# Heads normalised in place through a partition shuffle, and the second layer's first scores moved into the first layer's experts

## The chip, the cores and the metric

One Trainium2 chip, all 8 cores, each running the same program on its own 2 of the 16 images. The metric is device time in microseconds (us) of the slowest core. There are no collectives.

## The reference, cut to what matters

An image of 96 channels and 16x16 pixels passes a row-wise LSTM convolution, a spatial map, and then, as 256 tokens of 96 features, two layers of attention and mixture of experts. The part that the change touches is the end of the attention:

```
weights = softmax(where(causal, q k^T * scale, -inf))     # 6 heads of 16 features
ctx     = weights @ v                                     # per head, then side by side: [256, 96]
t       = t + ctx @ Wo + bo
t       = t + sum_e gate_e * (gelu(ln(t) W1_e + b1_e) W2_e + b2_e)   # 4 experts, the best 2 weighted
```

Both layers have this form; the second takes the first one's tokens through another layer norm.

## The kernel before, in words

Each engine has its own instruction stream, written out by hand, with semaphores between them; no planner orders anything, so the order of the calls is the order of the work. A core holds two images, b = 0 and 1. Each owns four of the eight PSUM banks (`own_bank(b, k)`), and the two are staggered so that one image's attention lies beside the other's.

The LSTM stage (rows 0 to 15, L560 its recurrent products) and the spatial map come first, until about 54 us. In a layer l, for one image:

- tokens are normalised (DVE: `norm_stats` L1081 to L1088, POOL: `rstd` L308, DVE: `norm_apply` L1093), transposed on TensorE (`transpose_tokens` L656), rounded by ScalarE (`round_tokens` L419) and split into a high and a low part on VectorE (`split_tokens` L1099), so that a product is three passes in the rounded format;
- `project_qk` (L667 to L671) makes queries and keys of a pair of heads, `round_qk` (ACT, L428) and `split_qk` (DVE, L1104) split them, `scores` (L697 to L706) makes the scores of a pair, `reduce_scores` (DVE, L1111) their block maxima, `make_shift` (L1118, L1119) a shift of them, `transpose_shift` (L715) and `copy_shift` (ACT, L439) turn it, `shifted_scores` (L733 to L741) makes the transposed, shifted scores, `exp` (ACT, L443) the unnormalised weights, and `causal` (POOL, L314 and L316) zeroes what lies behind the diagonal;
- `weighted_values` (L752) multiplies them with the values of three heads at a time (group g = 0 or 1). The values of a head carry a column of ones, so a head fills a block of 32 partitions: 16 of weighted values, 1 of the sum of the weights, 15 of zeros;
- ACT copies that to SBUF (`copy_pv`, L448), TensorE turns it (`transpose_pv`, L762), DVE takes the reciprocal of the 12 sums of a token (L1124) and multiplies (L1128), TensorE turns it back (`transpose_heads`, L768), ACT copies (`copy_heads`, L453), and TensorE projects (`project_heads`, L774);
- DVE adds the result to the tokens (L1135), the second layer norm follows, then `keep_warm` products on idle data (L527), and the experts: 12 slices i of 128 hidden features, `expert_hidden` (L798 to L802), `gelu` (ACT, L460), `expert_out` (L813, L817), and `add_expert` (DVE, L1190) after each third slice. Expert e takes the PSUM bank of expert e - 2, so it waits for that one's `add_expert`.

The order around the change: image 0's attention ends in `project_heads(l, 0)`, TensorE's next call after `shifted_scores(l, 1, 2)`. Image 1's head transposes and projection lie at slices 1, 2 and 4 of image 0's experts. At slices 5 to 11 of image 1's experts in the first layer, the second layer's tokens of image 0 are transposed, projected and its first two pairs of scores made; the third pair and `project_v` follow the last slice. VectorE has the same work written in its own order, with pieces of weight splitting (`low_part`, L965) between.

The SP queue issues the seven weight transfers at the start and the two stores at the end, nothing between.

Of the kernel before, what the change touches and what calls it, by code (L numbers as in the profile page):

```python
# [6 lines left out]
F32 = mybir.dt.float32  # L7
# [64 lines left out]
def build(nc, x_d, lstm_d, const_d, vecs_d, att_d, ffn_d, out_d):  # L72
    ctx = ExitStack()
    with ctx:
# [18 lines left out]
        def part(blob, at, name, rows=slice(None)):  # L93
# [71 lines left out]
        pv_sb = sb("pv_sb", [TR, B, NG, T])  # L165
        wait_carrier = sb("wait_carrier", [128, B * NH])
        den = sb("den", [128, B, NG * TB, NT])
        heads = sb("heads", [128, B, TB, C])
        heads_T = sb("heads_T", [C + 1, B, T])
# [23 lines left out]
        att_loaded = [sem(f"att_loaded{l}") for l in range(LAYERS)]  # L193
        ffn_loaded = [sem(f"ffn_loaded{l}") for l in range(LAYERS)]
# [19 lines left out]
        st_mm, exp_done, causal_done, pv_mm, pv_copied, pvT_mm = (sems(n) for n in (  # L214
            "st_mm", "exp_done", "causal_done", "pv_mm", "pv_copied", "pvT_mm"))
        den_done, heads_done, headsT_mm, headsT_copied, proj_mm, att_added = (sems(n) for n in (
            "den_done", "heads_done", "headsT_mm", "headsT_copied", "proj_mm", "att_added"))
# [33 lines left out]
        TOK = GATE = 0  # L251
        V = PV = 2
        QK = (1, 2, 3)
        SCORES = ((0, 1), (2, 3), (0, 1))
        SHIFT = HEADS = 3
# [5 lines left out]
        def _(sp):  # L261
# [6 lines left out]

            for b in range(B):
                sp.wait_ge(outT_copied, b + 1)  # L270
                sp.dma_start(out_d[b], out_sb[:, b, :]).then_inc(stored, 16)
# [3 lines left out]
        def _(pool):  # L275
            nc.gpsimd.memset(zero_gf[0:G1, :, :], 0.0).then_inc(hid_zeroed, 1)
            pool.wait_ge(hid_zeroed, 1)
            for n, (ap, value) in enumerate(((table_out[:], 0.0), (half_neg[:], -0.5), (xh[C:ROWS, :].bitcast(F32), 1.0),
                              (xl[C:ROWS, :].bitcast(F32), 0.0), (ones_r[:].bitcast(F32), 1.0), (ones[:], 1.0),
                              (heads_T[C:C + 1, :, :], 1.0), (euler[:], float(np.e)), (shift[:], 0.0), (mask_t[:].bitcast(F32), 0.0), (mask_t[0:1, 1, 0:G1 - 1].bitcast(F32), 1.0),  # L280
                              (mask_t[G1:G1 + 1, 1, 0:G1 - 1].bitcast(F32), 1.0),
                              (mask_s[G1:, 1, G1 - 1:].bitcast(F32), MASKED), (vals[:, :, :, D + 1:VD], 0.0))):
# [4 lines left out]
            nc.gpsimd.memset(vals[:, :, :, D:D + 1], 1.0).then_inc(vals_set, 1)  # L287
# [56 lines left out]
        def _(act):  # L344
# [101 lines left out]
            def copy_pv(l, b):  # L446
                act.wait_ge(pv_mm[b], NG * (l + 1))
                nc.scalar.activation(pv_sb[:, b, :, :].rearrange("p g t -> p (g t)"), own_bank(b, PV)[0:TR, :], ACT.Copy  # L448
                                     ).then_inc(pv_copied[b], 1)

            def copy_heads(l, b):
                act.wait_ge(headsT_mm[b], l + 1)
                nc.scalar.activation(heads_T[0:C, b, :], own_bank(b, HEADS)[0:C, 0:T], ACT.Copy).then_inc(headsT_copied[b], 1)  # L453

# [12 lines left out]
            for l in range(LAYERS):  # L467
# [7 lines left out]
                else:  # L475
                    copy_shift(l, 0)
                    exp(l, 0, 0)
                    exp(l, 0, 1)
# [8 lines left out]
                copy_pv(l, 0)  # L487
                copy_shift(l, 1)
                for h in range(NH):
                    exp(l, 1, h)  # L490
                    if h == 3:
                        copy_heads(l, 0)
# [3 lines left out]
                for i in range(NI):  # L496
                    gelu(l, 0, i)
                    if i == 0:
                        copy_pv(l, 1)
                    if i == 3:  # L500
                        copy_heads(l, 1)
                    if i == 10:
                        round_tokens(2 * l + 1, 1)
                for i in range(NI):
                    gelu(l, 1, i)
                    if l + 1 < LAYERS:

                        if i == 6:
                            round_tokens(2 * l + 2, 0)
                        if i in (8, 9, 10):  # L510
                            round_qk(l + 1, 0, i - 8)
                if l + 1 < LAYERS:
                    load_table(2 * l + 3, ACT.Exp)
                    copy_v(l + 1, 0)
                    round_tokens(2 * l + 2, 1)
# [5 lines left out]
        def _(pe):  # L521
# [222 lines left out]
            def weighted_values(l, b, g):  # L744

                pe.wait_ge(causal_done[b], NH * l + NT * (g + 1))
                if g == 0:
                    pe.wait_ge(exp_done[b], NH * l + 3)
                for k in range(TB):
                    for j in range(NT):  # L750
                        h = NT * g + j
                        last = mm(own_bank(b, PV)[VD * j:VD * (j + 1), g * T + k * HALF:(g + 1) * T], vals[:, TB * b + k, h, :],  # L752
# [3 lines left out]
            def transpose_pv(l, b):  # L756
                pe.wait_ge(pv_copied[b], l + 1)
# [647 lines left out]
```

## Time and profile before

| | us |
|---|---|
| three runs: lowest, median, highest | 172.23, 174.5, 175.27 |
| the profiled execution, its own time | 171.97 |
| its span (slowest core, first to last instruction) | 170.3 |
| spans of the eight cores | 167.1 to 170.3 |
| TensorE busy in the span | 145.9 (86%) |
| VectorE busy | 92.9 (55%) |
| ScalarE busy | 82.5 (48%) |
| GpSimd busy | 32.3 (19%) |

The profiled execution lies 1.67 us above its own span (launch and end) and 2.5 us below the median of the three runs. Matmul ends are modelled, so a busy TensorE is not TensorE at its peak. The granted clock of TensorE is a share of 2.4 GHz: 1.0 is the full one, 0.5 is 1.2 GHz.

### The profile page before, as it was taken

What the parts mean: (1) busy time and instruction counts of PE and PEld (TensorE: products, weight loads), DVE (VectorE), ACT (ScalarE), POOL (GpSimd) and SP (SyncE); (2) the same over time, 40 slices, a digit from 0 to 9 for tenths busy, and PEclk for the clock granted to TensorE, in tenths of its full rate; (3) what the DMA queues carried; (4) which work ended last, traced back from release to release, by engine and by line L of the source; (5) the groups of instructions that cost most, each with busy time, mean ns of one, the idle gap of its engine ahead of it and who ended that gap; (6) DMA issues with size and microseconds to landing.
All of it is one profiled execution on the core that took longest, in us unless ns stands there. A gap on an engine that the chain in (4) does not pass through costs nothing.

```text
span 170.3 us, 3598 instructions; the slowest of 8 cores (167.1 to 170.3 us)
## 1 busy us (share of the span) xinstructions
PE 145.9 (86%) x1365; PEld 119.6 (70%) x1365; DVE 92.9 (55%) x363; ACT 82.5 (48%) x222; POOL 32.3 (19%) x85
## 2 busy tenths in 40 slices
PE   6376867989994989887999999986989879999992
PEld 4366666866662977454699998975776547989991
DVE  2277778565657488924067578367145342842521
ACT  3135664554553645473434455652662734453541
POOL 7330000000013002535301060001240353013000
PEclk9999999999998799999569999995579999999999
DMA  4999800000000000000000000000000000000001
GB/s 123 251 306 327 305 7 2 4 0 4 0 0 2 4 0 0 2 4 0 0 0 4 0 0 2 4 0 2 0 0 4 0 0 0 4 0 0 0 4 46
DMA packets 1377, 6.00 MB, mean 35 GB/s; under 512 B 176, under 2 KB 400, under 8 KB 1104
## 3 DMA queue, kind: packets, MB, share of 16 engines
q1 hardware_dynamic: 1200, 5.54, 10.2%
q10 hardware_dynamic: 160, 0.23, 0.6%
q8 instruction: 11, 0.18, 0.4%
q14 instruction: 6, 0.05, 0.1%
HBM read 5.57 MB, written 0.20 MB: 34 GB/s over the span
## 4 chain that ended last, share of the span: by engine, by line
PE 63%; DVE 17%; ACT 6%; DMA 4%; issue 3%; POOL 3%; DVEq 0%; SPq 0%
PE psum L817 13%; DMA lstm_w<-in_lstm 4%; PE psum L798 4%; PE psum L560 4%; PE psum L802 3%; PE psum L799 3%; PE psum L752 3%; PE psum L667 3%; PE psum L588 3%; PE psum L813 2%; ACT probs_T L443 2%; PE psum L563 2%; PE psum L671 2%; PE psum L668 2%; DVE blk_max L1111 2%
## 5 line engine op out<-in xcount | busy, mean ns | idle before, releaser
L460 ACT ACTIVATE act_h<-psum,ffn_w 128x256 f32<-128x256 f32 x48 | 22.6, 473 | 23.2 <-PE psum L802 23.1
L817 PE MATMUL psum<-ffn_w,act_h 128*128 128x96 f32 x192 | 30.1, 284 | 0.0
L817 PEld LDWEIGHTS psum<-ffn_w,act_h 128*128 128x128 f32 x192 | 25.8, 196 | 1.8 <-issue 0.2
L798 PE MATMUL psum<-xh,w_high 128*128 128x256 f32 x48 | 17.8, 371 | 0.2
L560 PE MATMUL psum<-hid,lstm_w 112*48 112x32 f32 x120 | 10.4, 270 | 7.2 <-DVE hid L1040 6.1
L560 PEld LDWEIGHTS psum<-hid,lstm_w 112*48 112x48 f32 x120 | 8.5, 184 | 11.1 <-DVE hid L1038 9.3
L1104 DVE TENSOR_TENSOR qk_split<-psum,neg_high 112x512 fp32r<-112x512 f32 x12 | 8.2, 689 | 11.4 <-ACT neg_high L428 11.4
L802 PE MATMUL psum<-xl,w_high 128*128 128x256 f32 x48 | 14.0, 292 | 0.0
L799 PE MATMUL psum<-xh,w_low 128*128 128x256 f32 x48 | 13.7, 286 | 0.0
L428 ACT ACTIVATE neg_high<-psum,const 112x256 fp32r<-112x256 f32 x24 | 9.9, 471 | 7.1 <-PE psum L671 7.1
L308 POOL TENSOR_TENSOR ln_rstd<-ln_var,half_neg 128x2 f32<-128x2 f32 x8 | 6.0, 744 | 35.5 <-DVE ln_var L1088 35.3
L1111 DVE TENSOR_REDUCE blk_max<-psum 128x6 f32<-128x768 f32 x12 | 11.3, 953 | 2.5 <-PE psum L706 2.5
L544 PE MATMUL psum<-image,lstm_w 96*48 96x32 f32 x128 | 11.1, 268 | 1.7 <-DVE lstm_w L932 1.7
L1190 DVE SCALAR_TENSOR_TENSOR tok<-psum,gate,tok 128x96 f32<-128x96 f32 x28 | 7.6, 312 | 9.0 <-PE psum L817 8.8
L443 ACT ACTIVATE probs_T<-psum 128x384 f32<-128x384 f32 x24 | 10.2, 499 | 3.7 <-PE psum L741 3.7
L544 PEld LDWEIGHTS psum<-image,lstm_w 96*48 96x48 f32 x128 | 9.6, 194 | 2.5 <-DVE lstm_w L932 2.5
L546 PE MATMUL psum<-image,lstm_w 96*48 96x30 f32 x128 | 11.0, 266 | 0.0
L370 ACT ACTIVATE zero_gf<-psum 112x32 f32<-112x32 f32 x16 | 3.2, 198 | 15.5 <-PE psum L563 11.8
L798 PEld LDWEIGHTS psum<-xh,w_high 128*128 128x128 f32 x48 | 9.6, 199 | 1.6 <-issue 1.6
L314 POOL TENSOR_TENSOR wait_carrier<-half_neg 128x1 f32<-128x1 f32 x24 | 4.6, 192 | 30.8 <-ACT probs_T L443 30.8
L563 PE MATMUL psum<-hid,lstm_w 112*48 112x32 f32 x120 | 10.4, 268 | 0.0
L316 POOL TENSOR_SCALAR_AFFINE_SELECT probs_T<-probs_T 128x256 f32<-128x256 f32 x24 | 10.3, 429 | 0.0
(170 smaller groups left out, 344.5 us busy)
## 6 DMA issues: line engine op xcount, KB each, us to landing
ffn_w<-in_ffn SPq DMA_DIRECT2D x2, 1544.0 KB, 16.4
att_w<-in_att SPq DMA_DIRECT2D x2, 432.0 KB, 12.5
const<-in_const SPq DMA_DIRECT2D x1, 761.5 KB, 8.7
lstm_w<-in_lstm SPq DMA_DIRECT2D x1, 252.4 KB, 7.3
lstm_w<-in_lstm SPq DMA_DIRECT2D x1, 252.0 KB, 4.9
image<-in_x ACTq DMA_DIRECT2D x1, 192.0 KB, 5.2
out<-out_sb SPq DMA_DIRECT2D x2, 96.0 KB, 1.8
vecs<-in_vecs ACTq DMA_DIRECT2D x1, 34.0 KB, 7.1
```

The lines of the kernel that those rows point to most:

```text
L316: nc.gpsimd.affine_select(out=blocks, in_=blocks, compare_op=ALU.is_ge, fill=0.0, base=0, pattern=[[0, 2], [1, HALF]], channel_multiplier= ...
L443: nc.scalar.activation(probs_T[:, b, h, :], own_bank(b, SCORES[h // 2][h % 2])[:, 0:3 * HALF], ACT.Exp, scale=QK_SCALE[l]).then_inc(exp_do ...
L460: nc.scalar.activation(act_h[:, b, i % 3, :], own_bank(b, HIDDEN[i % 2])[:, 0:T], ACT.Gelu, bias=part(ffn_w[l], FFN_AT, "b1")[:, i:i + 1]) ...
L544: mm(gate_out(r, q), wi[:, 1, q, :], x, start=True, stop=False, skip_group_check=True)
L546: last = mm(gate_out(r, q)[:, :, 1:W], wi[:, 0, q, :], x[:, :, 0:W - 1], start=False, stop=False, skip_group_check=True)
L560: mm(gate_out(r, q), ws[:, 1, q, :], hid[:, r, :, 2:W + 2], start=False, stop=False, skip_group_check=True)
L563: last = mm(gate_out(r, q), ws[:, 0, q, :], hid[:, r, :, 0:W], start=False, stop=True, skip_group_check=True)
L798: mm(out, w1_high[l][:, w], xh[:, cols], start=True, stop=False)
L799: mm(out, w1_low[l][:, w], xh[:, cols], start=False, stop=False)
L802: mm(out, w1_high[l][:, w], xl[:, cols], start=False, stop=True).then_inc(h_mm[b], 1)
L817: last = mm(out[:, t, :], act_h[:, b, i % 3, t * HALF:(t + 1) * HALF], part(ffn_w[l], FFN_AT, "w2")[:, i * C:(i + 1) * C], start=False, st ...
L1111: nc.vector.tensor_reduce(blk_max[:, b, 2 * j:2 * j + 2, :], pair, AX.X, ALU.max).then_inc(s_max[b], 1)
```

## The change

Four things change.

**The heads.** The turn to tokens and back is gone: no `copy_pv`, `transpose_pv`, `transpose_heads` and `copy_heads`. For each group of three heads VectorE copies the block of 96 partitions and 256 tokens from PSUM to SBUF through a partition shuffle, in which every partition of a block of 32 receives partition 16 of it, the sum of the weights; takes the reciprocal of all 96x256; and multiplies the block in PSUM with it. The result is still features by tokens, which is what the projection needs as its stationary side.

**The projection.** It becomes two accumulated products for each tile of tokens, one for each group, with rows of `Wo` laid out to match the blocks of 32 (`wo_rows`), the bias row at the place of the sum. Eight small transfers on the SP queue, after GpSimd has zeroed the tile, load it. The result lies in bank 0 and not 3, the two groups' weighted values in banks 2 and 3 and not both in 2. Image 1's projection moves from slice 4 to slice 2.

**The start of layer 0.** `scores(0, 0, 0)` goes ahead of `project_qk(0, 1, 0)`, and the third `split_qk` ahead of the first `reduce_scores`.

**The turn of the layers.** In image 1's experts of layer 0, everything for the second layer is one slice earlier; the third pair of scores goes to slice 10 and `project_v` to slice 11; all three `reduce_scores` and `make_shift` go ahead of the last `add_expert`. Behind the last slice TensorE turns the shift and makes the first shifted scores before it turns image 1's tokens. Two `low_part` pieces move later. There are 3 more `keep_warm` products ahead of the experts of either layer, and 4 new ones at the turn.

```diff
-            def copy_pv(l, b):
-                act.wait_ge(pv_mm[b], NG * (l + 1))
...
-            def copy_heads(l, b):
...
             def weighted_values(l, b, g):
                 pe.wait_ge(causal_done[b], NH * l + NT * (g + 1))
-                if g == 0:
-                    pe.wait_ge(exp_done[b], NH * l + 3)
+                pe.wait_ge(exp_done[b], NH * l + 3 + g)
...
-            def transpose_pv(l, b):
...
-            def transpose_heads(l, b):
...
-            def project_heads(l, b):
-                pe.wait_ge(headsT_copied[b], l + 1)
-                for t in range(TB):
-                    last = mm(own_bank(b, HEADS)[:, t * C:(t + 1) * C], heads_T[:, b, t * HALF:(t + 1) * HALF],
-                              part(att_w[l], ATT_AT, "wo", slice(0, C + 1)), start=True, stop=True)
+            def project_heads(l, b):
+                pe.wait_ge(wo_loaded[l], 16 * (NT + 1))
+                pe.wait_ge(exp_done[b], NH * l + 5)
+                out = own_bank(b, HEADS)
+                for g in range(NG):
+                    pe.wait_ge(heads_done[b], NG * l + g + 1)
+                    for t in range(TB):
+                        last = mm(out[:, t * C:(t + 1) * C], heads[:, b, g, t * HALF:(t + 1) * HALF], wo_rows[l][:, g, :],
+                                  start=g == 0 and t == 0, stop=g == NG - 1, skip_group_check=True)
                 last.then_inc(proj_mm[b], 1)
...
             def normalise_heads(l, b):
-                dve.wait_ge(pvT_mm[b], l + 1)
-                pv = own_bank(b, HEADS)[:, 0:NG * TB * TR].rearrange("p (k j d) -> p k j d", k=NG * TB, j=NT)
-                nc.vector.reciprocal(den[:, b, :, :], pv[:, :, :, D]).then_inc(den_done[b], 1)
...
                 for g in range(NG):
+                    e, total = 2 * (NG * l + g), den[:, b, g, :]
+                    pv = own_bank(b, PV[g])[0:TR, 0:T]
+                    dve.wait_ge(pv_mm[b], NG * l + g + 1)
+                    nc.vector.stream_shuffle(total, pv, [D] * 32).then_inc(den_step[b], 1)
+                    dve.wait_ge(den_step[b], e + 1)
+                    nc.vector.reciprocal(total, total).then_inc(den_step[b], 1)
+                    dve.wait_ge(den_step[b], e + 2)
+                    tt(heads[:, b, g, :], pv, total, ALU.mult).then_inc(heads_done[b], 1)
...
                 project_heads(l, 0)
                 weighted_values(l, 1, 0)
-                keep_warm(HIDDEN[1], 4)
+                keep_warm(HIDDEN[1], 7)
...
-                        if i == 5:
+                        if i == 4:
                             transpose_tokens(2 * l + 2, 0)
                             pe.wait_ge(w_split, ATT_SPLIT[l + 1])
-                        if i in (7, 8, 9):
-                            project_qk(l + 1, 0, i - 7)
-                        if i in (10, 11):
-                            scores(l + 1, 0, i - 10)
+                        if i in (5, 6, 7):
+                            project_qk(l + 1, 0, i - 5)
+                        if i in (8, 9, 10):
+                            scores(l + 1, 0, i - 8)
+                        if i == 11:
+                            project_v(l + 1, 0)
...
                 if l + 1 < LAYERS:
-                    scores(l + 1, 0, 2)
-                    project_v(l + 1, 0)
+                    transpose_shift(l + 1, 0)
+                    shifted_scores(l + 1, 0, 0)
+                    keep_warm(NBANKS + HIDDEN[1], 4)
                     transpose_tokens(2 * l + 2, 1)
...
                 add_expert(l, 1, 1)
                 if l + 1 < LAYERS:
-                    for j in range(NJ):
-                        split_qk(l + 1, 0, j)
+                    split_qk(l + 1, 0, 1)
+                    reduce_scores(l + 1, 0, 0)
+                    split_qk(l + 1, 0, 2)
                 add_expert(l, 1, 2)
                 if l + 1 < LAYERS:
-                    reduce_scores(l + 1, 0, 0)
+                    reduce_scores(l + 1, 0, 1)
+                    reduce_scores(l + 1, 0, 2)
+                    make_shift(l + 1, 0)
                 add_expert(l, 1, 3)
                 if l + 1 < LAYERS:
                     next_norm_stats(l, 1)
-                    reduce_scores(l + 1, 0, 1)
+                    low_part(1, 1, 3)
                     norm_apply(first + 2, 1)
-                    reduce_scores(l + 1, 0, 2)
-                    make_shift(l + 1, 0)
```

## Rows read from the trace of the kernel before

**Rows 1.** The page: busy time, granted clock by slices, chain by engine.
```profile
PE 145.9 (86%) x1365; PEld 119.6 (70%) x1365; DVE 92.9 (55%) x363; ACT 82.5 (48%) x222; POOL 32.3 (19%) x85
PEclk9999999999998799999569999995579999999999
PE 63%; DVE 17%; ACT 6%; DMA 4%; issue 3%; POOL 3%; DVEq 0%; SPq 0%
```

**Rows 2.** Chain of waits, layer 0, image 0's heads: start us, us, what.
```profile
70.55 0.89 PE psum L752 x12
71.46 0.60 ACT pv_sb L448
72.10 0.55 PE psum L762 x4
73.30 1.63 ACT probs_T L443 x4
74.93 0.27 ACT heads_T L453
75.24 0.70 PE psum L774 x4
78.92 0.42 PE psum L656 x2
```

**Rows 3.** VectorE by form: shapes, count, busy us, mean ns, idle before.
```profile
L1104 DVE TENSOR_TENSOR qk_split<-psum,neg_high 112x512 fp32r<-112x512 f32 x12 | 8.2, 689 | 11.4 <-ACT neg_high L428 11.4
L1099 DVE TENSOR_TENSOR xl<-psum,xh 96x256 fp32r<-96x256 f32 x8 | 3.3, 418 | 3.4 <-ACT xh L419 3.3
L940 DVE DVE_READ_ACCUMULATOR refl_prod<-refl,vecs 32x1 f32 x16 | 1.1, 70 | 0.0
L1124 DVE RECIPROCAL den<-psum 128x12 f32<-128x12 f32 x4 | 0.9, 233 | 9.6 <-PE psum L762 9.6
L1160 DVE RECIPROCAL g_sum<-g_sum 128x2 f32<-128x2 f32 x4 | 0.7, 166 | 0.1
L1170 DVE SCALAR_TENSOR_TENSOR g_kept<-g_rank,g_prob 128x8 f32<-128x8 f32 x4 | 0.7, 167 | 0.1
L992 DVE RECIPROCAL refl_coef<-refl_coef 32x16 f32<-32x16 f32 x1 | 0.2, 241 | 0.0
```

**Rows 4.** Timeline, layer 0: start us, us, engine, line, idle before.
```profile
60.49 1.28 DVE L1104 TENSOR_TENSOR qk_split<-psum,neg_high 112x512 fp32r<-112x512 f32 x2
61.23 0.33 PE L697 MATMUL psum<-qk_split 48*128 48x128 f32 x2 [0.76 <-DVE qk_split L1104]
71.14 1.13 DVE L980 SCALAR_TENSOR_TENSOR b_split<-b_high,const,ffn_w 2x384 fp32r<-2x384 f32 x2
```

**Rows 5.** Chain of waits, image 0's experts, both layers.
```profile
85.70 0.64 PE psum L762 x4
87.83 0.43 PE psum L768 x2
143.43 0.35 PE psum L762 x4
144.61 0.42 PE psum L768 x2
```

**Rows 6.** Timeline of VectorE, the end of the gate differences, both layers.
```profile
81.45 0.17 DVE L1155 TENSOR_TENSOR g_diff<-psum,g_max 128x8 f32<-128x8 f32 x1
140.98 0.17 DVE L1155 TENSOR_TENSOR g_diff<-psum,g_max 128x8 f32<-128x8 f32 x1
```

**Rows 7.** Chain of waits, the turn of the layers to image 0's second projection.
```profile
113.23 0.63 PE psum L817 x4
115.44 0.87 DVE blk_max L1111
117.87 0.45 PE psum L656 x2
126.56 0.70 DVE qk_split L1104
134.78 0.70 PE psum L774 x4
```

**Rows 8.** Stages: us, busy us (count) of each engine, clock, DMA.
```profile
84.00:86.00 2.00, 2.00 (x10) 1.76 (x10) 0.00 (x0) 0.65 (x2) 0.00 (x0) 0.50 0.00 0
122.00:124.00 2.00, 2.00 (x12) 1.67 (x11) 0.69 (x1) 1.52 (x4) 0.57 (x3) 0.50 0.00 0
```

More of the change, by code:

```diff
@@ L164, in build @@
         probs_T = sb("probs_T", [128, B, NH, 3 * HALF])
-        pv_sb = sb("pv_sb", [TR, B, NG, T])
         wait_carrier = sb("wait_carrier", [128, B * NH])
-        den = sb("den", [128, B, NG * TB, NT])
-        heads = sb("heads", [128, B, TB, C])
-        heads_T = sb("heads_T", [C + 1, B, T])
+        den = sb("den", [TR, B, NG, T])
+        heads = sb("heads", [TR, B, NG, T])
+        wo_rows = [sb(f"wo_rows{l}", [TR, NG, C]) for l in range(LAYERS)]
         table_out = sb("table_out", [1, 2 * LAYERS + 1])
@@ L193, in build @@
         att_loaded = [sem(f"att_loaded{l}") for l in range(LAYERS)]
+        wo_loaded = [sem(f"wo_loaded{l}") for l in range(LAYERS)]
         ffn_loaded = [sem(f"ffn_loaded{l}") for l in range(LAYERS)]
@@ L250, in own_bank @@
         def own_bank(b, k): return bank[NBANKS * b + k]
-        TOK = GATE = 0
-        V = PV = 2
+        TOK = GATE = HEADS = 0
+        V = 2
+        PV = (2, 3)
         QK = (1, 2, 3)
         SCORES = ((0, 1), (2, 3), (0, 1))
-        SHIFT = HEADS = 3
+        SHIFT = 3
         HIDDEN = (1, 2)
@@ L267, in _ @@
                 sp.dma_start(ffn_w[l][:, :], ffn_d[l]).then_inc(ffn_loaded[l], 16)
+            sp.wait_ge(setup, SETUP_N)
+            for l in range(LAYERS):
+                wo = part(att_d[l], ATT_AT, "wo", slice(0, C + 1))
+                by_head = wo[0:C, :].rearrange("(g j d) c -> j d g c", g=NG, j=NT)
+                for j in range(NT):
+                    sp.dma_start(wo_rows[l][VD * j:VD * j + D, :, :], by_head[j]).then_inc(wo_loaded[l], 16)
+                sp.dma_start(wo_rows[l][D:D + 1, 0, :], wo[C:C + 1, :]).then_inc(wo_loaded[l], 16)
             for b in range(B):
@@ L497, in _ @@
                     gelu(l, 0, i)
[L498 to L501, printed above, removed]
                     if i == 10:
@@ L514, in _ @@
                     copy_v(l + 1, 0)
+                    copy_shift(l + 1, 0)
+                    exp(l + 1, 0, 0)
+                    exp(l + 1, 0, 1)
                     round_tokens(2 * l + 2, 1)
@@ L838, in _ @@
                 if l == 0:
+                    project_qk(l, 1, 0)
+                    scores(l, 0, 1)
                     project_qk(l, 1, 1)
-                    scores(l, 0, 1)
+                    scores(l, 0, 2)
                     project_qk(l, 1, 2)
-                    scores(l, 0, 2)
                     scores(l, 1, 0)
```

65 lines of the change are left out of this document (15 added, 50 removed).

## The prediction

> **What bounds the kernel now.** The page comes first [rows 1]: TensorE is busy for 86% of the span and 63% of the chain that ended last is its own, but VectorE has 17% and ScalarE 6% of that chain. So the kernel alternates between stretches bound by TensorE (the experts) and serial chains (attention's ends). The granted clock is the other thing to see: two dips among 40 slices, in the experts' start of layer 0 and at the turn of the layers; the stage table has both at 0.50, which is 1.2 GHz, with TensorE busy throughout [rows 8]. Both follow on gaps: TensorE waits before image 0's tokens at 78.92 [rows 2], and from the last slice's end at 113.86 to `project_v`, held until the second block maximum ends at 116.31 [rows 7]. Then I read the chain where the diff touches it: heads [rows 2, 5], turn [rows 7], and the timeline at layer 0's start [rows 4]. From 99 us on image 1's experts, and from 148 us everything to the end, TensorE is full and nothing on other engines is late.
>
> **The price that decides: a reciprocal of 96x256.** The trace has three small ones: 2 elements per partition take 166 ns, 12 take 233, 16 take 241; an ordinary operation takes 167 for 8 and 418 for 256 [rows 3]. So other operations grow by 1.0 ns an element ((418-167)/248), and the reciprocal by 67/10 = 6.7 between 2 and 12, by 75/14 = 5.4 between 2 and 16. From below: were it only as the others, 0.42 us. From above: if the 67 ns are the price of each further 8 elements, 166 + 31x67 = 2.24 us. The two slopes carried on give 233 + 244x6.7 = 1.87 and 241 + 240x5.4 = 1.53. I take their mean, 1.70, since it is nearest to what the three rows draw; 0.42 and 2.24 stay as ends.
> The Trainium skill (VectorE: DVE Perf Modes, Walkthrough: the 8-slice pipeline in each mode) describes the reciprocal as an iterative divide with a repeat count of 8; if that were 8 cycles of 0.96 GHz an element, an estimate from that page is 256x8/0.96 = 2.13 us, which would put the sum 3.1 us higher than mine. The three rows speak for something dearer than one element per cycle, not for which.
>
> The shuffle is not in the trace. Ends: 0.16 (the cheapest small operation) and 0.69 (an operation of 512 elements); I take the 96x256 read of PSUM, 0.42, plus 0.07 for a possible load of its pattern, as the read-out L940 costs [rows 3]. The product is the same 0.42. With three gaps of 0.03, a group costs 0.49 + 1.70 + 0.42 + 0.09 = 2.70, and the two groups 5.40, against 0.23 + 0.42 before. With the ends of the reciprocal the pair costs 2.84 or 6.48.
>
> **Step 1, start of layer 0, image 0's heads.** TensorE waits 0.76 us for the third split, which stands behind a block maximum of 0.96 and ends at 61.2 [rows 4]. Put first, it ends about 1.4 earlier; the maxima follow back to back, so shift, exponentials and POOL's mask come 1.0 earlier. VectorE is free at 71.14 + 1.13 = 72.27, now 71.27. The second weighted values (end 71.44, now 70.4) are no longer what is late: VectorE is. Heads end at 71.27 + 5.40 = 76.67, the projection's last part 0.70 later, 77.37; before 75.24 + 0.70 = 75.94 [rows 2, 4]. **+1.43.** Gone without gain of their own are `copy_pv` 0.60, the first transposes 0.55, the exponentials' 1.63 in front of `copy_heads`, and 0.27: VectorE's pair replaces all. Three more warm products (0.21 each at full clock) fill the layer norm's wait: 2.98 us from 75.94 to 78.92, of which weighted values and seven products take 2.3.
>
> **Step 2, image 0's experts in layer 0.** TensorE loses 0.64 + 0.43 [rows 5] and gains half a projection, some 0.42. VectorE begins the pair at 81.62 [rows 6] and ends at 87.0; TensorE reaches slice 2 at about 87.2 at the low clock of this stretch. Nothing waits. **-0.65.** Gates and `add_expert` follow on VectorE no later than before.
>
> **Step 3, the turn.** The third scores (0.6) and `project_v` (0.66) move from behind the last slice into TensorE's full stretch, where they cost their time; the last slice ends about 1.25 later, 115.1. There, the second split/maximum order costs TensorE some tenths at slice 9. Behind it the order of things is what gains: image 1's tokens no longer stand behind `project_v` and maxima. From the end of the slice, `add_expert` 0.55, statistics 0.95, POOL 0.77, normalising 0.57 give 3.0: transposed at 118.1 against 117.87 [rows 7]. But shift and first shifted scores are done, and the clock is held by filler: the three projections take 2.1 in place of the 3.9 at 1.2 GHz, and then ScalarE is the chain (round, two exponentials, round, round: 3.4) with the third split 0.7. Its end comes 8.9 after the slice: 124.0 against 127.26 [rows 7]. **-3.26.** This is the change's one large gain.
>
> **Step 4, image 0's heads in layer 1.** From that split's end to the projection's end the kernel took 135.48 - 127.26 = 8.22 [rows 7]. Now: three maxima and shift 3.15, the pair 5.40, projection 0.70: 9.25. **+1.03.**
>
> **Step 5, image 0's experts in layer 1.** Here the clock is full. Without transposes TensorE comes to slice 2 at 144.25; the pair runs from 141.15 [rows 6] to 146.55. TensorE stands 2.3 us in `project_heads(1, 1)`, with the experts behind it; it saves 0.35 + 0.42 [rows 5] and a short wait. **+1.50.**
>
> **At nothing:** the eight transfers (SP idle from 5 us on, needed past 70), GpSimd's memsets (as many columns as before, before the first use), DVE's moved weight pieces (idle time beside experts), ACT's removed copies (ACT is 48% busy).
>
> Sum: 1.43 - 0.65 - 3.26 + 1.03 + 1.50 = **+0.05**.
>
> **The clock.** The cores are not alike: those whose clock fell in the experts' start of layer 0 have spans of 168.7 to 170.3, the others 167.1 to 168.6; a fall costs about 1.5 us. TensorE's new gaps of 3 us ahead of both projections of image 0, and 2.3 in step 5, are longer than any that it has there now, and the time is the slowest of eight cores. I add 0.6 of a fall, **+0.9**. Together +1.0.
>
> The profiled execution took 171.97; the three runs have a median of 174.5. The four executions' mean is 173.5, and I put the sum on that: **174.5 us**, no change that this kernel's runs can tell (2% is 3.5 us).
>
> **Rivals.**
> - *The reciprocal costs 2.24* (slower). The pair takes 6.48; steps 1, 4, 5 gain 1.08 each, and step 2 turns into a wait of 0.9: +4.1 on my sum, 178.6 us. For it: 166 to 233 is one jump; against: 12 and 16 differ by 8. It decides from about 2.1 us. Chance 0.22.
> - *The clock falls in both layers* (slower). The gap ahead of `project_heads(l, 0)` brings 1.2 GHz; seven warm products then take twice as long and delay the tokens by up to 1.6, and the experts' start runs slow, 1.5: 3.1 for a layer, 173.5 + 0.05 + 6.2 = 179.7. For it: shorter gaps already did so on four of eight cores. Against: it comes back within some 6 us of work. Chance 0.13.
> - *The reciprocal grows as other operations do* (faster). At 0.42 the pair takes 2.84: step 1 -1.1, then bound by the shifted scores; step 4 -0.9; step 5 -0.35, no wait; 2 and 3 as above: 173.5 - 6.3 = 167.2. Against it: the 16-element row lies 70 ns above an ordinary one. The Trainium skill (Vector Engine (DVE) Microarchitecture Reference, Measured stream behaviour on trn2) gives built-in operations one column per cycle, 1.04 ns; that is the rule by which it would come out so, and the trace's ordinary rows agree with it at 1.0. Chance 0.15.
> - *Forecast* (reciprocal 1.5 to 1.9, at most one fall): 0.50, 171 to 177.
>
> **Range.** 170 to 180: the lower end is 1.53 for the reciprocal, no fall and a run as low as the profiled one; the upper takes in both slower rivals. It leaves out the cheap reciprocal and tails. Faster 0.19 (cheap reciprocal, and a little of the forecast if the turn gives more), within 0.48, slower 0.33.
>
> **What would show it.** The reciprocal's row in VectorE's groups by form, 96x256, eight of them: 1.5 to 1.9 us. `project_heads` waiting on VectorE's heads in both layers, L774's successor, with TensorE idle 3 us. At the turn, tokens transposed 3.0 after the last slice and the third split of image 1 some 9 after. Granted clock near 1 at 116 to 126. If the reciprocal's row says 0.42, steps 1, 4, 5 fall together; if the clock at the turn is still 0.5, step 3 is worth 0.6 less.

## The result, and the profile after

The changed kernel takes **191.42 us** (median of four runs, 188.65 to 191.81) against 174.34 of the kernel before in four; the ratio is 1.0956 [1.0513, 1.1399]. The forecast was 174.5, in a range of 170 to 180. Every ratio, here and below, is taken over those runs of a kernel that fall in the faster of two states (of the changed kernel's, 188.65 and 191.22), while a median takes in all its runs. The profiled execution is the highest of the four, 191.81, with a span of 190.0 on core 2; its cores span 182.7 to 190.0, so all eight are slower than the slowest of before.

The page of after, core 2: busy time, granted clock in 40 slices, the chain by engine, answering to [rows 1].

```profile
PE 161.2 (85%) x1367; PEld 132.2 (70%) x1367; DVE 111.2 (59%) x383; ACT 79.3 (42%) x214; POOL 32.3 (17%) x85
PEclk9855555555557999579856999999655596559998
PE 64%; DVE 18%; DMA 8%; ACT 4%; issue 3%; POOL 1%; SPq 1%; DVEq 0%
```

TensorE issues two instructions more than before and is busy 15.3 us longer: it is slower, not fuller. The 5s in slices 2 to 11 lie in the LSTM stage, where they cost next to nothing (the first layer norm begins at 53.3 on this core and between 51.9 and 53.1 on the other seven, of which two had them too). Behind it there are four stretches with 5s where before had two; from the trace, at 76 to 83, 93 to 103, 134 to 151 and 158 to 172 us.

VectorE by form (shapes, count | busy us, mean ns | idle before). All three prices were forecast well: 0.49, 1.70 and 0.42 us.

```profile
L1100 DVE STREAM_SHUFFLE den<-psum 96x256 f32<-96x256 f32 x8 | 3.5, 439 | 0.0
L1102 DVE RECIPROCAL den<-den 96x256 f32<-96x256 f32 x8 | 14.0, 1749 | 0.3
L1104 DVE TENSOR_TENSOR heads<-psum,den 96x256 f32<-96x256 f32 x8 | 3.4, 420 | 0.3
```

The chain of waits of core 2 (start us, us, what): image 0's heads and warm products in layer 0, image 1's heads, and the same place in layer 1.

```profile
72.71 0.44 DVE den L1100
73.17 1.76 DVE den L1102
74.96 0.36 DVE heads L1104
75.31 0.44 DVE den L1100
75.78 1.76 DVE den L1102
77.56 0.43 DVE heads L1104
78.04 1.17 PE psum L753 x4
80.64 2.88 PE psum L518 x7
...
88.68 0.44 DVE den L1100
89.15 1.76 DVE den L1102
90.93 0.43 DVE heads L1104
91.41 0.69 PE psum L753 x4
...
147.26 3.29 PE psum L518 x7
```

The pair of groups runs from 72.71 to 77.99, 5.3 us where 5.40 was worked out. The projection behind it (L753) takes 1.17 and not 0.70, and the seven warm products (L518) 2.88 and 3.29 where 1.5 was assumed: both run at 1.2 GHz. And image 1's pair, forecast to be done before TensorE needs it, now is in the chain, with TensorE's own timeline (idle before, releaser) beside it:

```profile
88.94 0.61 PE L753 MATMUL psum<-wo_rows,heads 96*128 96x96 f32 x4
91.41 0.69 PE L753 MATMUL psum<-wo_rows,heads 96*128 96x96 f32 x4 [1.86 <-DVE heads L1104]
```

What follows such a wait is seen in windows. Core 3 (us, busy us (count) of PE, PEld, DVE, ACT, POOL, clock, DMA):

```profile
88.00:90.00 2.00, 0.81 (x8) 0.65 (x6) 1.96 (x3) 0.46 (x1) 0.00 (x0) 1.00 0.00 0
90.00:92.00 2.00, 1.34 (x12) 1.34 (x12) 1.76 (x10) 0.23 (x1) 0.00 (x0) 1.00 0.00 0
92.00:94.00 2.00, 2.00 (x12) 1.76 (x11) 1.76 (x10) 0.72 (x2) 0.00 (x0) 0.73 0.00 0
94.00:96.00 2.00, 2.00 (x12) 2.00 (x11) 0.79 (x5) 0.47 (x1) 0.70 (x1) 0.50 0.00 0
```

TensorE stands for 1.85 of 4 us at full clock, then is full, and while it is full the clock falls. In layer 1 the same projection waits as long. In core 2 that wait runs from 156.8 to 158.6, and the clock falls at 158.0, before the wait has ended:

```profile
154.00:158.00 4.00, 2.78 (x22) 2.37 (x19) 3.93 (x5) 0.95 (x2) 0.97 (x1) 1.00 0.00 0
158.00:162.00 4.00, 3.37 (x15) 3.14 (x15) 3.23 (x18) 0.47 (x1) 0.00 (x0) 0.50 0.02 4
162.00:166.00 4.00, 4.00 (x18) 3.83 (x19) 1.05 (x6) 1.18 (x3) 0.70 (x1) 0.50 0.00 0
```

**Where the time went.** Stage lengths, worked out from the trace as means over the eight cores of the profiled executions. Each stage ends where an instruction starts, E alone where one ends. A runs from the first `norm_apply` to `add_attention` of image 0; B from there to the bias product of image 0's first expert; C to that of image 1's first expert; D to image 1's last `add_expert` in layer 0; E to the end of the last `split_qk` of layer 1, which is image 1's third; F, G and H answer to A, B and C in layer 1 (F from E's end).

| kernel | A | B | C | D | E | F | G | H | span, mean |
|---|---|---|---|---|---|---|---|---|---|
| before | 23.5 | 7.6 | 14.4 | 14.6 | 13.3 | 8.3 | 7.0 | 13.6 | 168.5 |
| after | 25.7 | 8.1 | 18.9 | 16.8 | 9.4 | 12.5 | 8.6 | 18.9 | 185.5 |
| heads_only | 26.3 | 7.2 | 17.9 | 14.9 | 13.3 | 9.7 | 7.3 | 18.7 | 181.8 |
| order_only | 22.8 | 7.1 | 13.9 | 16.8 | 9.4 | 11.1 | 7.6 | 14.0 | 169.4 |
| late | 25.5 | 7.9 | 14.2 | 17.7 | 10.2 | 9.9 | 7.9 | 14.0 | 174.0 |
| fill, core 4 | 25.7 | 7.0 | 15.6 | 16.8 | 9.4 | 10.8 | 7.0 | 15.6 | 174.2 |
| order_fill, core 4 | 23.2 | 7.0 | 13.6 | 16.8 | 9.4 | 8.5 | 7.0 | 13.6 | 165.3 |

The last two are single cores whose clock is never below 1.0 between 56 us and their last instructions. They say what the new heads cost at full clock: +2.5, +2.0, +2.3 and +2.0 in A, C, F and H, **8.8 us**. In F it is 2.5 against before, since order_fill's own idle products cost 0.3 there (8.5, where order_only's cores without a fall in F have 8.25, as before); with that it is 9.1. After lost 17.0 against before (mean spans). Its new order gives back 2.3 (A 0.6, D and E together 1.7). That makes some 6.8 us at full clock, and some 10 us are left. They go with the low clock: C and H grew by 4.4 and 5.3, where they grow by 2.0 each at full clock.

### The profile page after: what moved, and what is told of

Read it like the earlier page. It is cut to its first block, busy times and chain, and to the rows that moved or that the text cites. A ratio compares the mean times of both kernels' runs of the same rounds, so it can differ in the third digit from the quotient of the medians.

```text
span 190.0 us, 3626 instructions; the slowest of 8 cores (182.7 to 190.0 us)
## 1 busy us (share of the span) xinstructions
PE 161.2 (85%) x1367; PEld 132.2 (70%) x1367; DVE 111.2 (59%) x383; ACT 79.3 (42%) x214; POOL 32.3 (17%) x85
## 4 chain that ended last, share of the span: by engine, by line
PE 64%; DVE 18%; DMA 8%; ACT 4%; issue 3%; POOL 1%; SPq 1%; DVEq 0%
PE psum L796 14%; DMA ffn_w<-in_ffn 8%; DVE den L1102 6%; PE psum L777 4%; PE psum L518 4%; PE psum L781 3%; PE psum L778 3%; PE psum L742 3%; PE psum L753 3%; PE psum L792 2%; PE psum L551 2%; PE psum L579 2%; PE psum L658 2%; PE psum L662 2%; PE psum L554 1%
## 5 line engine op out<-in xcount | busy, mean ns | idle before, releaser
L796 PE MATMUL psum<-ffn_w,act_h 128*128 128x96 f32 x192 | 34.9, 317 | 0.0
L796 PEld LDWEIGHTS psum<-ffn_w,act_h 128*128 128x128 f32 x192 | 30.6, 228 | 2.0 <-issue 0.7
L777 PE MATMUL psum<-xh,w_high 128*128 128x256 f32 x48 | 19.8, 413 | 0.1
L1164 DVE SCALAR_TENSOR_TENSOR tok<-psum,gate,tok 128x96 f32<-128x96 f32 x28 | 7.6, 312 | 18.7 <-PE psum L796 18.6
L551 PE MATMUL psum<-hid,lstm_w 112*48 112x32 f32 x120 | 10.4, 270 | 8.7 <-DVE hid L1014 7.2
L518 PE MATMUL psum<-idle 128*128 128x512 f32 x31 | 14.3, 605 | 1.5 <-DVE idle L899 1.5
L781 PE MATMUL psum<-xl,w_high 128*128 128x256 f32 x48 | 15.3, 319 | 0.0
L1102 DVE RECIPROCAL den<-den 96x256 f32<-96x256 f32 x8 | 14.0, 1749 | 0.3
L753 PE MATMUL psum<-wo_rows,heads 96*128 96x96 f32 x32 | 6.9, 362 | 6.0 <-DVE heads L1104 6.0
L535 PE MATMUL psum<-image,lstm_w 96*48 96x32 f32 x128 | 10.6, 261 | 1.2 <-DVE lstm_w L906 1.2
L450 ACT ACTIVATE probs_T<-psum 128x384 f32<-128x384 f32 x24 | 10.2, 498 | 3.0 <-PE psum L732 2.9
L518 PEld LDWEIGHTS psum<-idle 128*128 128x128 f32 x31 | 8.5, 296 | 4.2 <-DVE idle L899 1.5
L330 POOL TENSOR_TENSOR g_exp<-euler,g_diff 128x8 f32<-128x8 f32 x4 | 6.5, 1637 | 28.5 <-DVE g_diff L1129 28.5
L778 PEld LDWEIGHTS psum<-xh,w_low 128*128 128x128 f32 x48 | 10.9, 228 | 0.0
```

The source lines that it names most:

```text
L450: nc.scalar.activation(probs_T[:, b, h, :], own_bank(b, SCORES[h // 2][h % 2])[:, 0:3 * HALF], ACT.Exp, scale=QK_SCALE[l]).then_inc(exp_do ...
L518: mm(bank[at][:, 0:n], idle[:, 0:HALF], idle[:, 0:n], start=True, stop=True)
L535: mm(gate_out(r, q), wi[:, 1, q, :], x, start=True, stop=False, skip_group_check=True)
L551: mm(gate_out(r, q), ws[:, 1, q, :], hid[:, r, :, 2:W + 2], start=False, stop=False, skip_group_check=True)
L753: last = mm(out[:, t * C:(t + 1) * C], heads[:, b, g, t * HALF:(t + 1) * HALF], wo_rows[l][:, g, :], start=g == 0 and t == 0, stop=g == NG ...
L777: mm(out, w1_high[l][:, w], xh[:, cols], start=True, stop=False)
```

## The experiments

Two theories stood at the start. A: the heads lose the time, as waits of TensorE for VectorE's pair, and through the low clock that follows them. B: the new order of the turn loses it. The kernels of one batch share runs of the kernel before: their medians are 172.5 for the first four kernels below, 172.52 for the next four and 172.01 for the last four. Kernels of different batches are compared by their ratios as well.

**heads_only**: the heads, their projection and its place at slice 2; starts and turn as before, four warm products.

```
-                dve.wait_ge(pvT_mm[b], l + 1)
...
+                    nc.vector.stream_shuffle(total, pv, [D] * 32).then_inc(den_step[b], 1)
...
                     if i == 2:
-                        transpose_heads(l, 1)
-                    if i == 4:
                         project_heads(l, 1)
```

> The kernel before with the heads' change alone: shuffle, reciprocal, product and two-part projection; the start of layer 0, the turn of the layers and the four warm products as before. Theory A (the reciprocals of 1.75 us, by their chains and by the gaps that they make on TensorE, are the loss): all of the loss is here, and the turn's gain is missing: 190 to 196 us. Theory B (the new order of the turn is what loses, by the 17 us at 1.2 GHz behind it): at most the chains' 4 us above the kernel before, 176 to 180 us.

Measured 188.75 (188.14 to 189.59), ratio 1.0961 [1.0865, 1.1057]: the whole loss, with none of the new order, though 188.75 lies just under the 190 to 196 that theory A had given. E is before's and D within 0.4 of it; C and H have nearly after's length. Core 3, windows:

```profile
88.00:92.00 4.00, 2.15 (x18) 1.85 (x17) 3.67 (x12) 0.48 (x1) 0.00 (x0) 1.00 0.00 0
92.00:96.00 4.00, 4.00 (x21) 3.90 (x21) 2.14 (x11) 1.42 (x3) 0.69 (x1) 0.57 0.00 0
```

The same picture as in after: 1.85 us of waiting, then a full TensorE at 0.57. Theory A holds.

**order_only**: the new start and the new turn with the old heads. The lines are against after.

```
-            def project_heads(l, b):
-                pe.wait_ge(wo_loaded[l], 16 * (NT + 1))
...
+            def transpose_pv(l, b):
+            def transpose_heads(l, b):
+            def project_heads(l, b):
+                pe.wait_ge(headsT_copied[b], l + 1)
```

> The kernel before with the new start of layer 0 and the new turn (with its four warm products), the heads as before. Theory A: the turn gains, its step 13.3 us of before becomes 9.4 or less and the last experts' 2.2 us are paid: 170 to 173 us, granted clock high behind the turn. Theory B: slower than before, 178 to 185 us, with 10 us or more at 1.2 GHz behind the turn.

Measured 174.2 (172.19 to 175.24, ten runs), ratio 1.0096 [1.0031, 1.0161]. Neither the gain that theory A had left for it nor theory B's loss. The turn does what it was to do (E 13.3 to 9.4, for 2.2 more in D), but F grows. The cores:

```profile
core 4: 166.9 us, clock 0.842
core 7: 172.5 us, clock 0.931
```

Core 7's TensorE at the turn, the waits in its timeline, and then its windows:

```profile
118.78 0.42 PE L656 MATMUL psum<-const,ln_x 128*96 128x128 f32 x2 [1.14 <-DVE ln_x L1094]
124.73 0.33 PE L697 MATMUL psum<-qk_split 48*128 48x128 f32 x2 [1.47 <-DVE qk_split L1105]
```

```profile
122.00:124.00 2.00, 1.27 (x17) 0.98 (x15) 1.16 (x3) 2.00 (x7) 1.06 (x4) 1.00 0.00 0
124.00:126.00 2.00, 1.27 (x13) 0.92 (x16) 1.87 (x3) 0.71 (x2) 1.06 (x4) 0.75 0.00 0
126.00:128.00 2.00, 2.00 (x20) 1.29 (x14) 0.63 (x1) 0.00 (x0) 0.00 (x0) 0.50 0.04 8
```

TensorE waits 1.14 us for image 1's tokens and 1.47 for its third split. Behind the second come 17.1 us at 0.5 (125.0 to 142.1 in the trace), and F takes 12.5. All eight cores have these two waits. Three others fell for 17.1 us too, core 2 for 13.7 and core 5 for 6.8. Cores 4 and 6 kept the clock there: F 8.25, span 166.9; they fell at 134.7, in G. (Most of what lowers core 4's mean clock to 0.842 lies in the LSTM stage.) So the cure of the fall at the turn only moved it, some 10 us later in six cores, and made it longer in five of them.

**cheap**: everything of the change, with one cheap operation in place of the reciprocal, so that the heads are multiplied by the sums and not divided.

```
-                    nc.vector.reciprocal(total, total).then_inc(den_step[b], 1)
+                    tt(total, total, total, ALU.max).then_inc(den_step[b], 1)
```

> The changed kernel with each 96x256 reciprocal replaced by a maximum of the tile with itself, so the heads are multiplied by the sum of their weights and not divided: the same shapes and waits, 0.42 us for 1.75. Theory A: eight times 1.33 us are gone from the pairs, the two stalls in front of the projections shrink under 1 us and the clock does not fall in the experts: 166 to 171 us. Theory B: the low clock behind the turn stays, 180 us or more.

Measured 173.87 (173.22 to 175.2, twelve runs), ratio 1.0116 [1.0057, 1.0175]; slower than was expected of it, and 17.6 us under after by the medians (by the ratios, 1.0956 and 1.0116, some 14.5). C and H are 13.3 in all cores, 0.3 under before's shortest, so without the reciprocal's length nothing waits at slice 2. What is left is order_only's low clock in F (10.8 in the mean). Eight instructions of 1.33 us more each, 10.6 us in sum and four of them meant to lie beside TensorE's work, cost more than their own length.

**late**: image 1's projection at slice 5.

```
-                    if i == 2:
+                    if i == 5:
                         project_heads(l, 1)
```

> The changed kernel with image 1's projection at slice 5 of image 0's experts and not at slice 2, so that TensorE does not stand for the second reciprocal. If the stall at slice 2 and the low clock that follows it are the loss in the experts (13.6 us before, 17 to 21 in the changed kernel), both experts' stages return to 14 to 15 us: 180 to 184 us. If the experts lose their clock for another reason (the warm products, the gap ahead of image 0's projection), it stays within 3 us of the changed kernel's 188 to 192.

Measured 178.1 (176.61 to 179.01), ratio 1.0287 [1.0148, 1.0426]: below the expected. **One number gives back 13.3 us** by the medians, some 11.5 by the ratios. C is 14.2 and H 14.0 in every core; the wait for the heads is gone, and one of 0.39 us for an `add_expert` behind VectorE's pair is left. Core 3, to be held against after's windows of the same core:

```profile
88.00:90.00 2.00, 2.00 (x17) 1.77 (x16) 1.86 (x6) 0.87 (x3) 0.00 (x0) 1.00 0.00 0
94.00:96.00 2.00, 1.99 (x16) 1.69 (x15) 1.64 (x6) 1.30 (x4) 0.47 (x1) 1.00 0.00 0
```

**fill**: after with idle products ahead of the projections, so that TensorE waits as long but is hardly still. The wait for the exponentials is made one stricter with it, and is so in fill_late and all_fill too.

```
-                pe.wait_ge(exp_done[b], NH * l + 5)
+                pe.wait_ge(exp_done[b], NH * (l + 1))
                 out = own_bank(b, HEADS)
+                keep_warm(NBANKS * b + 1, (12, 10)[b])
                 for g in range(NG):
```

> The changed kernel with 12 idle products (128x512) in front of either projection of image 0 and 10 in front of either projection of image 1, in a bank that nobody uses then; all waits and stalls on VectorE stay. It keeps TensorE busy in the gaps without shortening them. If the stalls' own length is the loss, it stays at 188 us or gets worse. If most is the clock that falls after the stalls, the clock stays at 1.0 in both experts' stages, whose times are then the kernel before's 13.6 us and some 3 for the stall (17): 177 to 182 us.

Measured 182.01 (181.61 to 183.24), ratio 1.0553 [1.0462, 1.0643]. That is the upper end of what was expected, though C and H, at 15.6 in every core, are shorter than the 17 given for them. After has 15.4 to 21.4: the same wait for VectorE, now with the clock at 1.0. (15.4 is after's core 5 in H, the one core with no fall there.) This separates the two parts of the loss in C and H: the wait for the heads makes each 2.0 us longer than before's 13.6, the rest was the clock. The cores still differ:

```profile
core 4: 174.2 us, clock 1.000
core 5: 179.3 us, clock 0.959
```

Cores 0 and 4 have no low stretch behind the LSTM. Core 5 has one at 127 to 141, in F, cores 1, 3, 6 and 7 one at 115 to 126, in D and E, and core 2, the slowest, has both (114 to 124 and 131 to 141): all of them where this run had put no filler.

**fill_late**: fill's 12 products for image 0, and image 1's projection at slice 5.

```
-                    if i == 2:
+                    if i == 5:
                         project_heads(l, 1)
...
+                keep_warm(NBANKS * b + 1, (12, 0)[b])
```

> The changed kernel with image 1's projection at slice 5, and the 12 idle products in front of image 0's projection alone. With the clock held there, the fall of 7 us in the stage before the experts goes, and so does the doubled time of the seven warm products: the stage from the projection to the first expert's bias returns from 7.8 to 7.0 us in both layers. 174 to 177 us against 178.1 for the late projection alone; if the gap there costs nothing, 178.

Measured 179.0 (177.6 to 179.36), ratio 1.037 [1.0279, 1.0461]: a miss, no better than late. B and G are 7.0 in all cores, as expected, 1.0 less than late's each; F took it back, 14.8 against 9.9. Core 0, F's start:

```profile
124.00:128.00 4.00, 3.06 (x32) 2.49 (x32) 3.20 (x5) 0.93 (x3) 1.06 (x4) 0.81 0.01 4
128.00:132.00 4.00, 4.00 (x25) 2.58 (x26) 3.86 (x10) 0.82 (x2) 0.00 (x0) 0.50 0.00 0
```

That is order_only's second wait behind the turn, 1.46 us up to 124.9. In late, the clock of six cores had fallen ahead of it (at 114 to 116) and was just back; one of the six, core 4, fell again behind it.

**order_fill**: order_only with more idle products in its two waits; of the first, 0.45 us is left, of the second nothing.

```
-                    keep_warm(NBANKS + HIDDEN[1], 4)
+                    keep_warm(NBANKS + HIDDEN[1], 7)
...
                     scores(l, 1, 0)
+                    pe.wait_ge(exp_done[0], NH * l + 4)
+                    keep_warm(3, 7)
                     scores(l, 1, 1)
```

> The new start and turn without the new heads, with 3 more idle products at the turn (7 for 4) and 7 more in layer 1 between scores(1, 1, 0) and scores(1, 1, 1), where TensorE stands 1.5 us for the third split. Theory: the turn's gain of 4 us (13.3 to 9.4) is real and lost again because the clock falls just after it, for 17 us, in which the heads take 12.4 in place of 8.3 us. With the gap filled all cores go as those two did that kept the clock (166.9 us span): 168 to 170 us, below the kernel before. Rival: the clock falls all the same, 173 to 175.

Measured 171.99 (169.27 to 172.35, four runs; before 172.52), a little above what was expected, too few alike for a ratio. F is 8.5 in all eight cores. Core 4 of order_only, and then of order_fill:

```profile
118.00:122.00 4.00, 2.54 (x32) 2.13 (x33) 2.93 (x5) 3.18 (x9) 2.13 (x8) 1.00 0.00 0
122.00:126.00 4.00, 3.77 (x45) 2.59 (x39) 2.07 (x5) 1.30 (x3) 0.00 (x0) 1.00 0.01 4
```

```profile
118.00:122.00 4.00, 4.00 (x34) 3.56 (x33) 2.04 (x4) 3.75 (x10) 1.29 (x6) 1.00 0.00 0
122.00:126.00 4.00, 4.00 (x49) 2.68 (x49) 3.05 (x6) 0.40 (x2) 0.83 (x3) 1.00 0.02 4
```

The falls that remained lay in B and the start of C (two cores) and in G and H (six).

**start_only**: the new start of layer 0 alone.

```
-            project_qk(0, 1, 0)
...
+                    project_qk(l, 1, 0)
+                    scores(l, 0, 1)
                     project_qk(l, 1, 1)
-                    scores(l, 0, 1)
...
+            split_qk(0, 0, 2)
             reduce_scores(0, 0, 0)
-            split_qk(0, 0, 2)
```

> The kernel before with the new start of layer 0 alone (first scores ahead of the other image's first projection, third split ahead of the first maximum). By step 1 of the prediction it brings the chain forward by 1.0 us: 171.5 us beside 172.5. If the start is worth less: 172.5.

Measured 171.4 (170.03 to 173.03, eleven runs), ratio 0.9958 [0.9908, 1.0007]: as expected, but not clear of no change. A is 0.6 shorter, where the prediction had 1.0.

**best**: order_fill with seven warm products ahead of the experts instead of four.

```
-                keep_warm(HIDDEN[1], 4)
+                keep_warm(HIDDEN[1], 7)
                 transpose_tokens(2 * l + 1, 0)
```

> The new start and turn with the old heads and the filled gap in layer 1, and 7 idle products for 4 ahead of the experts of either layer, where the filled order still lost its clock in most cores (two cores at 80 to 87 us, six at 134 to 145). Theory: a gap of 1.1 us before the tokens is what is left; filled, all cores come to the 165.3 us span of the one core that never fell: 167 to 168.5 us, 2 to 3% below the kernel before. Rival: the extra products delay the tokens in cores that fall all the same: 171 to 173.

Measured 169.54 (167.75 to 171.47, six runs) against 172.01: ratio **0.977 [0.9706, 0.9834]**, 1.7 to 2.9% below the kernel before. A, B, C, F, G and H are at their full-clock lengths in all eight cores of the profiled run, its slowest. Cores 2 and 7 alone fell, at 110 to 121, in D and E. Cores 2 and 6, then core 2's windows, and a timeline row of its TensorE:

```profile
core 2: 169.7 us, clock 0.815
core 6: 164.2 us, clock 0.865
```

```profile
108.00:110.00 2.00, 1.32 (x14) 0.97 (x12) 1.68 (x5) 0.24 (x1) 0.00 (x0) 1.00 0.00 0
110.00:112.00 2.00, 2.00 (x12) 1.73 (x13) 0.49 (x1) 1.88 (x3) 0.00 (x0) 0.59 0.00 0
```

```profile
108.83 0.33 PE L697 MATMUL psum<-qk_split 48*128 48x128 f32 x2 [0.68 <-DVE qk_split L1107]
```

This is the new turn's second pair of scores at slice 9, which waits for the third split, and that stands behind a block maximum in the new order. Core 6 stands as long there (1.32 busy of 2.00 at 106 to 108) and keeps its clock; its mean of 0.865 is that of the LSTM stage.

**half**: the change with the reciprocal on the first 128 columns only; the others are multiplied by the sum itself.

```
-                    nc.vector.reciprocal(total, total).then_inc(den_step[b], 1)
+                    nc.vector.reciprocal(total[:, 0:HALF], total[:, 0:HALF]).then_inc(den_step[b], 1)
```

> The changed kernel with the reciprocal over the first 128 columns only; the other half of the heads is multiplied by the sum of its weights. If its cost is linear from 16 elements (241 ns) to 256 (1749 ns), 6.28 ns an element, the row says 944 ns. The stall at slice 2 then shrinks by 1.6 us, to under 1. If the loss goes with the length of the reciprocals, it halves: 180 us. If it is a threshold (the clock falls from some length of the stall on, and not below), it is nearly gone: 174 to 176, as with the maximum.

Measured 175.97 (175.72 to 176.92), ratio 1.0244 [1.0183, 1.0304].

```profile
L1102 DVE RECIPROCAL den<-den 96x128 f32<-96x128 f32 x8 | 7.6, 949 | 0.3
```

Half the columns take 949 ns, 6.25 ns less for each column left out. C and H are 13.8 in every core: 0.8 us less in each of a pair's two reciprocals frees slice 2 of all but 0.25 us of the wait, and of the low clock. The time is the 174 to 176 of a loss nearly gone and not the 180 of a loss that goes with the length. The falls at image 0's heads (73 to 82) remained in all cores, those at and behind the turn in five. Against after that is 15.5 us by the medians, some 12 by the ratios, for eight reciprocals shortened by 6.4 in sum.

**warm4**: late with four warm products ahead of the experts.

```
-                keep_warm(HIDDEN[1], 7)
+                keep_warm(HIDDEN[1], 4)
```

> The late projection of image 1 with 4 idle products ahead of the experts as before, not 7. The stage from image 0's attention to the first expert's bias took 7.8 us with seven products at the low clock in the late version, and 7.0 at the full clock. If the three extra ones cost time at the low clock, it comes to 7.2 and the kernel to 176.5 to 177.5; if they bring the clock back earlier, it becomes slower, 179 to 181.

Measured 176.34 (176.07 to 176.56), ratio 1.025 [1.0183, 1.0316]. B is 7.3 and G 7.2 against late's 7.9 and 7.9: 1.3 us together, as expected of extra products at the low clock. The medians are 1.8 us apart, but in the whole time the two are not told apart, as late's ratio is 1.0287 [1.0148, 1.0426]. The chain's row, where after has 2.88 for seven:

```profile
82.11 2.00 PE psum L518 x4
```

**all_fill**: late with order_fill's fillers at the turn and 12 idle products ahead of image 0's projection.

```
-                    if i == 2:
+                    if i == 5:
...
-                    keep_warm(NBANKS + HIDDEN[1], 4)
+                    keep_warm(NBANKS + HIDDEN[1], 7)
...
+                keep_warm(NBANKS * b + 1, (12, 0)[b])
...
+                    keep_warm(3, 7)
```

> The changed kernel with all three repairs: image 1's projection at slice 5, 12 idle products in front of image 0's projection, 7 at the turn and 7 between scores(1, 1, 0) and scores(1, 1, 1). It shows what the new heads cost with the clock held nearly throughout: with the old heads and no fall a core took 165.3 us; the pairs add 2.5 us in layer 0 and 2.3 in layer 1 in image 0's chain and 0.6 twice in the experts: 171.3 us of span, 172 to 174 us, still no better than the kernel before. If the clock was not what held the late version at 178, it stays there.

Measured 177.74 (174.09 to 178.43, four runs; before 172.01). In the profiled execution the three cores with no fall between the LSTM and their last instructions span 170.1 to 171.2, as worked out. The five others were longer, and cores 1 and 4 (175.7), whose clock fell at 114 to 124, set the time: a miss, and even the lowest run, 174.09, lies just above the range. Even without a fall the new heads span 5.6 us more in the mean than best's such cores (164.2 to 166.8).

## Why the prediction was wrong

- **The price, right.** The pair takes 5.3, forecast 5.40. The reciprocal's 1749 ns lie between the two slopes. Going by 12 and 16 elements and by 128 and 256 it is linear, (1749 - 241) / 240 = 6.28 ns an element. The estimate of 2.13 us took the repeat count of 8 that the Trainium skill (VectorE: DVE Perf Modes, Walkthrough: the 8-slice pipeline in each mode) names for 8 cycles an element; the measured growth is 6.0 cycles of 0.96 GHz. The Trainium skill's slope of 1.04 ns a column (Vector Engine (DVE) Microarchitecture Reference, Measured stream behaviour on trn2) agrees with ordinary operations here (418 ns for 256, 689 for 512: 1.06), and the reciprocal's is six times that. The shuffle, at 439 ns, has one size only. Both rivals on the price fell with it.
- **Step 1, +1.43: too small.** A grew by 2.2. The heads cost 2.8 (heads_only against before) where 1.43 + 1.0 = 2.43 was worked out, partly since the projection ran at 1.2 GHz (1.17 for 0.70); the new start gave 0.6 and not 1.0.
- **Step 2, -0.65: wrong, and the first step that failed in its mechanism.** It put the wait at nothing. I took TensorE's arrival at slice 2 (87.2) from a stretch at 1.2 GHz [rows 8], where it came just behind the pair's end (87.0). In the changed kernel, low clock lies ahead of this stretch (to 82.9) and not in it; TensorE comes some 2 us sooner and stands for 1.85. At full clock C grew by 2.0 (fill), with the falls that followed by 4.4 in the mean. The kernel before had this in it: its cores 0, 1, 2 and 6 run the stretch at full clock, core 0 for one:

```profile
84.00:86.00 2.00, 1.96 (x18) 1.79 (x17) 1.67 (x10) 1.14 (x3) 0.00 (x0) 1.00 0.00 0
```

  There TensorE is at slice 2's head transposes 3.5 us behind the gate differences (81.4 to 84.9), and on core 5, which the step used, 6.0 (81.6 to 87.6); the pair takes 5.3.
- **Step 3, -3.26: half right.** E shrank by 3.9 where 4.5 was worked out (13.4 to 8.9), and D grew by 2.2 where 1.25 was reckoned: 0.7 of it is the wait for the split at slice 9, which I had put at "some tenths". (The new order has the token transposes of the second layer one slice earlier, and its projections and scores two.) Net -1.7. At the turn the clock is held as forecast, 1.00 from 116 to 126 in all cores of after. That it stays so was wrong: it fell behind the turn, in F, for 17 us in every core, after waits of 1.14 and 1.46, the second of which I had not seen.
- **Step 4, +1.03: too small.** F is +4.2; at full clock +2.5 (fill's core 4), and the rest is 1.2 GHz. G, +1.7, was in no step: the seven warm products that were to fill an idle wait take 3.29 at low clock, and outlast it. With four products in place of seven G is 0.7 shorter (warm4 against late). Only the rival on the clock had this, at 1.6.
- **Step 5, +1.50: wait right, price wrong.** The wait was forecast at 2.3 and is 1.85; at full clock H grew by 2.0 (fill). In after it grew by 5.3 in the mean, by 1.8 to 7.8 across cores: the 1.8 is core 5, which kept its clock, and in the seven others it fell for 3 to 14 us.
- **The clock term, +0.9: the error that counts.** I priced "0.6 of a fall of 1.5 us" by the spans of before's cores, where half had one fall beside that at the turn. After has four on seven cores and three on core 5, the time is that of the core with the longest, and a fall doubles every product in TensorE's fullest stretches. The rival "the clock falls in both layers" named the mechanism, but at 3.1 a layer and a chance of 0.13; it placed the low clock at image 0's projection alone, not at image 1's. Fill and late show this last one to be the costly one.

So the sum at full clock should have been about +6.8: 9.1 for the heads, 2.3 back for the order. With it alone the time would be 173.5 + 6.8 = 180.3, already above the range; the rest goes with the low clock. Of that rest, fill took back 8.7 us (mean spans, 185.5 to 176.8) without shortening a wait.

Shown: the heads lose the time (heads_only, order_only); both the wait at slice 2 and a low clock behind it are the larger part (late, half, fill). Not shown: why the same gap is followed by a fall in one core and not in the next. The wait of 0.68 us at slice 9 stands in every core of every kernel with the new turn; within some 3 us of it the clock fell in six cores of late, five of fill, two each of cheap, best and all_fill, and in none of after, order_only, order_fill, fill_late, half and warm4. No run changed that gap alone.

## What to carry to other kernels

Before moving work onto a second engine, find where the full engine will first need the result, at full clock and not at the speed of the profile you have, and leave slack there: 2 us of waiting in TensorE's fullest stretch cost 2 us by themselves here, and up to 6 more by the clock that fell with them. A gap in TensorE's work that a serial chain makes unavoidable is worth filling with idle products, but only as many as fit at 1.2 GHz too. A gain at one gap may only move the low clock to the next: look at the whole row of granted clocks of every core, since the slowest one sets the time.

## What the runs showed of the hardware

- A reciprocal costs 166, 233, 241, 949 and 1749 ns for 2, 12, 16, 128 and 256 elements in a partition, 6.3 ns for each further one, six times an ordinary operation. A partition shuffle of 96x256 from PSUM takes 439 ns, near another read of PSUM of that size (418), and the load of its pattern ahead of it 9 ns.
- TensorE's granted clock fell from 1.0 to 0.5 while TensorE was full, some 2 us behind a gap of 1.85 us, and stayed there for 3.4 us on one core and 10.2 on another (after, cores 3 and 2, at image 1's first projection). Behind the turn it stayed for 17.1 us (order_only, core 7), with TensorE full in every window of 2 us from 126 to 142.
- Idle products into an unused PSUM bank kept it at 1.0 through the same waits (fill, order_fill, best). In the chain of waits ten of them take 2.34 us at full clock (fill, core 4), and seven 2.88 to 3.29 at the low one (after, core 2).
